# Passing from stage to stage on data's semaphores instead of block ends, in an eight-core chain of attention, experts and state space

**Profiler page.** The page is one execution under the profiler, slowest core; times in us unless marked ns, Lnnn a source line. Parts: engine busy times, 40 slices in busy tenths (PEclk is TensorE's granted clock), DMA queues, the critical chain, the costliest instruction groups (busy, mean ns, idle before and its releaser), DMA issues. The chain is left out here.

```text
span 372.1 us, 5896 instructions; the slowest of 8 cores (368.1 to 372.1 us)
## 1 busy us (share of the span) xinstructions
PE 341.7 (92%) x2110; PEld 170.8 (46%) x2110; DVE 245.6 (66%) x490; ACT 207.4 (56%) x463; POOL 130.4 (35%) x136
## 2 busy tenths in 40 slices
PE   4988798999999999899989999689999999999995
PEld 3654232232232333444434575455356765356763
DVE  0589897887477442579987347847678647768642
ACT  2661234464664776386657367332698472598463
POOL 4058444445200000008856002205765202855400
PEclk9999999999999999999999989999999999999999
DMA  7575991000000000467965000000130000120000
GB/s 166 159 198 130 288 320 34 1 2 1 0 2 0 3 0 0 153 219 223 284 235 186 0 2 1 2 0 0 31 70 4 2 1 0 30 65 8 2 3 28
DMA packets 9893, 26.52 MB, mean 71 GB/s; under 512 B 1596, under 2 KB 5180, under 8 KB 9084
## 3 DMA queue, kind: packets, MB, share of 16 engines
q1 hardware_dynamic: 9720, 26.01, 24.2%
q10 hardware_dynamic: 144, 0.13, 0.1%
HBM read 22.01 MB, written 2.95 MB: 67 GB/s over the span
## 5 line engine op out<-in xcount | busy, mean ns | idle before, releaser
L792 ACT ACTIVATE probs<-psum 128x512 f32<-128x512 f32 x64 | 37.6, 596 | 39.6 <-PE psum L612 34.7
L882 DVE TENSOR_REDUCE row_max<-psum 128x1 f32<-128x512 f32 x64 | 40.9, 683 | 11.8 <-PE psum L592 11.5
L1052 POOL TENSOR_TENSOR hidden_parts<-hidden_gated,hidden_parts 128x512 f16<-128x512 f32 x22 | 27.4, 1252 | 25.2 <-ACT hidden_parts L1136 25.2
L2130 ACT ACTIVATE l_probs<-psum,l_negmax,l_rq 128x128 f32<-128x128 f32 x64 | 28.5, 462 | 5.6 <-DVE l_negmax L2228 5.6
L1136 ACT ACTIVATE hidden_parts<-hidden_gated 128x512 f16<-128x512 f32 x32 | 19.3, 625 | 12.5 <-DVE hidden_gated L1229 10.0
L503 POOL TENSOR_TENSOR rot<-turned_halves 128x512 f32<-128x512 f32 x16 | 20.4, 1294 | 16.6 <-DVE turned_halves L876 16.6
L1825 POOL TENSOR_TENSOR l_probs<-l_probs,l_prob_inverse 128x256 f32<-128x256 f32 x32 | 18.9, 612 | 16.7 <-DVE l_prob_inverse L2233 16.7
L509 POOL TENSOR_TENSOR rot_lo<-rot,rot_hi 128x512 f16<-128x512 f32 x16 | 18.3, 1154 | 18.2 <-ACT rot_hi L785 18.2
L610 PE MATMUL psum<-rot_hi,angle_hi 128*128 128x512 f16 x64 | 24.6, 385 | 0.0
L611 PE MATMUL psum<-rot_lo,angle_hi 128*128 128x512 f16 x64 | 24.3, 379 | 0.0
L612 PE MATMUL psum<-rot_hi,angle_lo 128*128 128x512 f16 x64 | 24.3, 379 | 0.0
(11 more groups left out here) (349 smaller groups left out, 837.7 us busy)
## 6 DMA issues: line engine op xcount, KB each, us to landing
values<-gate_rows SPq DMA_DIRECT2D x10, 512.0 KB, 7.8
l_weights<-in_l_weights SPq DMA_DIRECT2D x2, 2075.5 KB, 13.7
keys<-in_keys SPq DMA_DIRECT2D x1, 2048.0 KB, 12.1
values<-in_values SPq DMA_DIRECT2D x1, 2048.0 KB, 19.2
values<-values SPq DMA_DIRECT2D x14, 128.0 KB, 2.3
l_consts<-in_l_consts SPq DMA_DIRECT2D x1, 1104.0 KB, 7.7
ss_weights<-in_ss_weights SPq DMA_DIRECT2D x1, 949.0 KB, 6.2
q_slots<-values SPq DMA_DIRECT2D x6, 128.0 KB, 4.1
```

Source lines behind the costliest of these rows:

```text
L792: nc.scalar.activation(probs[(4 * t + j) % 3][:, 2 * pair + rr], score_banks(t, j, pair)[rr], ACT.Exp, scale=SCALE).then_inc(exped, 1)
L882: nc.vector.tensor_reduce(row_max[:, k, pair, rr:rr + 1], rough_banks(u, k)[rr], AX_X, ALU.max).then_inc(maxed, 1)
L1052: nc.gpsimd.tensor_tensor(hg_parts[x % (BEHIND + 1)][:, 1], hg[x % BEHIND][:], hg_parts[x % (BEHIND + 1)][:, 0], ALU.subtract).then_inc(po ...
L2130: last = nc.scalar.activation(probs[u % 2][:, slot], score[u % 2][n][:, P * e:P * e + P], ACT.Exp, bias=negmax[u % 2][:, slot:slot + 1], s ...
```

**Old kernel.**

| | us |
|---|---|
| median of 3 runs | 373.9 (372.59 to 375.29) |
| the profiled execution, its own time | 373.87 |
| span of its slowest core (7) | 372.1 |
| spans of the eight cores | 368.1 to 372.1 |
| PE busy on core 7 | 341.7 (92% of the span) |
| DVE, ACT, POOL busy | 245.6, 207.4, 130.4 |

**Computes.**

```
x = LN(x + attn0(x))          # per-token mix; folded by the kernel into one linear map
x = LN(x + ffn0(x))           # relative attention (16 heads), then 32 experts, 4 chosen per token:
    src = x + attention(LN_affine(x)) @ wo
    x2  = LN(src) * g2 + b2
    prob = sigmoid(x2 @ sel_w);  top 4 of 32 -> gate
    out = src + sum_e gate_e * (relu(x2 @ keys_e) @ values_e)
x = LN(x + state_space(x))    # Mamba-like: B, C, z, dt, decay; here in its quadratic form
x = LN(x + local(x))          # two layers of windowed attention and a gated feed-forward
```

**Patch.** The attention, the experts and the state space become one Block. Each `phase_` function no longer opens a Block but returns its five engine programs, and `build` calls them one behind the other within one Block. The local stage keeps its own Block, and seam 3 keeps its two meetings.

In place of seams 1 and 2 stand these waits. The last turn's add counts on `norm.y` directly, so the `sem_inc` of DVE is gone; SP and POOL wait for `norm.y` at 2 before they start the experts' programs. A new semaphore `norm.done` is counted by L141's instruction; PE and POOL wait for it at 2 before the state space.

The semaphore numbers are cleared at other times. The attention's semaphores are split in two sets. SP clears the first set when `added` has reached 3 (the third of the four turns' adds), behind the issue of the experts' keys and values. It clears the second set at the end of its experts' program. After each it counts `cleared` up by one, and every engine waits for `cleared` at 1 before its experts' program and at 2 before its state-space program. The experts use the numbers of the first set, the state space those of the second. The numbers of experts and state space are cleared together at seam 3.

```diff
     def vector(self, dve, n, out):
         for p in range(2):
             dve.wait_ge(self.inverse, 2 * n + p + 1)
-            nc.vector.tensor_tensor(out[p], self.cent_ps[p], self.rstd[p], ALU.mult)
+            nc.vector.tensor_tensor(out[p], self.cent_ps[p], self.rstd[p], ALU.mult).then_inc(self.done, 1)
...
+def clear_semaphores(engine, sems):
+    nums, at = sorted({s.num for s in sems}), 0
+    while at < len(nums):
+        end = at
+        while end + 1 < len(nums) and nums[end + 1] == nums[end] + 1:
+            end += 1
+        engine.sem_clear(range(nums[at], nums[end] + 1))
+        at = end + 1
...
 # relative attention, SP, behind its last loads
             c.experts_load(sp, d)
+            sp.wait_ge(added, TURNS - 1)
+            clear_semaphores(sp, first_ph.sems)
+            sp.sem_inc(c.cleared, 1)
 # relative attention, DVE, add(t)
-    nc.vector.tensor_tensor(c.resid[:, cols], ..., o_ps, ALU.add).then_inc(added, 1)
+    nc.vector.tensor_tensor(c.resid[:, cols], ..., o_ps, ALU.add).then_inc(
+        added if t < TURNS - 1 else c.norm.y, 1)
...
 # experts
+    SP:   sp.wait_ge(norm.y, 2)      # ahead of the load of sel_w
+    POOL: pool.wait_ge(norm.y, 2)
-    DVE:  dve.sem_inc(norm.y, 2)
     SP:   c.local_consts.load(sp, d)
+          clear_semaphores(sp, c.used_late)
+          sp.sem_inc(c.cleared, 1)
 # state space
+    POOL: pool.wait_ge(c.norm.done, 2)
     PE:   pe.wait_ge(ss.here, 32)
+          pe.wait_ge(c.norm.done, 2)
...
+        with nc.Block() as block:
...
+            @block.tensor
+            def _(pe):
+                attention.tensor(pe)
+                pe.wait_ge(c.cleared, 1)
+                experts.tensor(pe)
+                pe.wait_ge(c.cleared, 2)
+                space.tensor(pe)
...
+        with nc.Block() as block:
+            @block.sync
+            def _(sp):
+                clear_semaphores(sp, experts_sems + space_sems)
```

More of the change, by code:

```diff
@@ L1 @@
 from contextlib import ExitStack
+from dataclasses import dataclass
 import numpy as np
@@ L154, in sem @@
         return s
[L156 to L171, removed]
     def sb(self, name, shape, dt=F32):
@@ new lines, in sync, with widen_gates @@
+        def sync(sp):
+            def widen_gates(pair):
+                first, slot = DIRECT[2 * pair], pair % GATE_SLOTS
+                if pair >= GATE_SLOTS:
+                    sp.wait_ge(gated, DIRECT[2 * (pair - GATE_SLOTS) + 1] + 1)
+                sp.dma_start(wide_gates[slot], gate_rows[first:first + 2].partition_broadcast(P)).then_inc(wide_here[slot], 16)
+            sp.wait_ge(norm.y, 2)
+            sp.dma_start(w[:], d["sel_w"]).then_inc(loaded, 16)
+            c.ss.load(sp, d)
+            c.local[0].load(sp, d)
+            sp.wait_ge(rows_ready, 1)
+            sp.dma_start(gate_rows, gate_rows_in[:]).then_inc(rows_written, 16)
+            sp.wait_ge(rows_written, 16)
+            for pair in range(PAIRS_AHEAD_OF_WEIGHTS):
+                widen_gates(pair)
+            c.local[1].load(sp, d)
+            for pair in range(PAIRS_AHEAD_OF_WEIGHTS, len(DIRECT) // 2):
+                widen_gates(pair)
+            c.local_consts.load(sp, d)
+            clear_semaphores(sp, c.used_late)
+            sp.sem_inc(c.cleared, 1)
@@ new lines, in gpsimd @@
+        def gpsimd(pool):
+            pool.wait_ge(norm.y, 2)
+            nc.gpsimd.memset(run_on[:], 1.0).then_inc(set_up, 1)
+            pool.wait_ge(set_up, 1)
+            nc.gpsimd.memset(run_on[:, :, 0:1], 0.0).then_inc(set_up, 1)
+            for x in range(NE):
+                if x not in LOW_ON_VECTOR:
+                    pool.wait_ge(high_ready, x + 1)
+                    nc.gpsimd.tensor_tensor(hg_parts[x % (BEHIND + 1)][:, 1], hg[x % BEHIND][:], hg_parts[x % (BEHIND + 1)][:, 0],
+                                            ALU.subtract).then_inc(pool_low, 1)
@@ new lines, in gpsimd @@
+        def gpsimd(pool):
+            pool.wait_ge(c.norm.done, 2)
+            nc.gpsimd.memset(one[:], 1.0).then_inc(set_up, 1)
+            nc.gpsimd.memset(ncs[:], 0.0).then_inc(set_up, 1)
+            pool.wait_ge(x_copied, 2)
+            pool.wait_ge(cc_ready, 1)
+            pool.wait_ge(prod_ready, 1)
+            nc.gpsimd.tensor_tensor(by_head(xc), by_head(xt[:]), per_head(cc[:]), ALU.mult).then_inc(xc_ready, 1)
+            pool.wait_ge(own_ready, 1)
+            nc.gpsimd.tensor_tensor(by_head(xd), by_head(xt[:]), per_head(own[:]), ALU.mult).then_inc(xd_ready, 1)
@@ L2472, in build @@
         c.stored = c.sem("stored")
-        phase_relative_attention(c, d)
+        c.used_early, c.used_late, c.cleared = [], [], c.sem("semaphores_cleared")
+        attention = phase_relative_attention(c, d)
         c.ss, c.local_consts = StateWeights(c), LocalConstants(c)
```

1842 lines of the change are left out of this document (916 added, 926 removed).

**Forecast.** PE is busy 92% of the span and core 7 sets the time, so only stretches where all engines stand still can gain. Sum: 0.74 + 0.59 - 0.07 = 1.26 us off 373.87, forecast 372.6 us, range 370.8 to 374.1.

**After the run.** The kernel needs nearly the same time, 0.42% less.

The changed kernel takes **372.09 us** in the median of 20 runs (370.88 to 374.24), against 373.75 us for the kernel before on the same chip. The ratio is 0.9958, with a 95% interval of 0.9945 to 0.9970: 1.57 us less. The forecast was 1.26 us less, and 372.6 us.

The account below looks back on a forecast made before the run.

Parts of the forecast that it names:

- Removed are the two meetings with the clearing between them: Seams 1 and 2: the change was said to remove these there, while seam 3 keeps its own.
- Seam 1: Attention to experts: sel_w's load issued 0.74 us earlier, lands last and sets the gain, 0.74 us (0.47 to 1.13).
- If it takes the same 3.42 us: Seam 1: sel_w's load, issued at 150.62, takes core 7's 3.42 us from issue to L1174 and lands at 154.04.
- the prediction's 1.13 us: Seam 1: the norm's chain gains 1.13 us, which sets the gain on cores where sel_w's load is quick.
- I carry the full 0.74: Experts: L1174's gain of 0.74 us is kept up to their end, with 0.47 as the lower end.
- Seam 2: Experts to state space: L1408 starts at 211.55 instead of 212.14, a gain of 0.59 us (0.32 to 0.64).
- 0.02 more for the second wait instruction on PE: Seam 2: PE's added wait for norm.done costs 0.02 us on top of a hand-over of 0.03.
- Seam 3: State space to local stage: SP also clears the experts' numbers, adding 0.07 us (0 to 0.14).
- Rival 1: State space: core 7's clock fall, 1.26 us, goes with PE's idle time at seam 2; time 371.35, chance 0.33.
- Rival 2: Seam 1: sel_w lands quickly on the slowest core, so the norm sets the gain; time 372.2 us, chance 0.10.
- Rival 3: Long Block: a late instruction refill stalls PE where it has work, about 3.42 us; time 376.0, chance 0.06.
- Rival 4: Seams: their time comes back, for instance by sel_w landing later as it is issued earlier; time 373.9, chance 0.06.

Follow-up runs that it names:

- e2: Kernel with only seam 2 closed, the attention in its own Block with a clearing Block behind it; ratio to the kernel before 0.9977.
- e5: Changed kernel with a Block per stage, so one meeting at each seam, clearings where the change puts them; ratio to the kernel before 0.9972.
- e10: Kernel before with all its seams, only the clearing behind the last stage and its meeting left out; 373.33 against 373.62 us, ratio 0.9995.
- e0: The changed kernel, unaltered, measured once more beside other runs; 371.41 us, ratio to the kernel before 0.9951.
- e1: Changed kernel with the state space in its own Block behind a clearing Block, so only seam 1 is closed; ratio to the kernel before 1.0002.
- e4: Changed kernel with two of four filling products at seam 2 taken out, so PE idles about 1.1 us there; 373.01 us, ratio to the kernel before 0.9990.
- e3: Changed kernel with sel_w in its own buffer, loaded in the attention, so nothing at seam 1 waits for it; 371.11 us, ratio to the kernel before 0.9944.

**Why the prediction was right or wrong.**

**The time** lay in its range, 0.3 us from the forecast by the ratio, and that closeness is in part luck: two terms were left out of the sum (the end, and the clock, which stood as a rival), and against them the largest term, seam 1, came short on the slowest core.

**The failed step: what is removed.** "Removed are the two meetings with the clearing between them", said of seams 1 and 2, and seam 3 "the change keeps". The fourth place, behind the last store, was missed: 0.41 us on every core. The text ahead of the prediction names that place ("A fourth pair stands at the program's end"), but neither its account of the change nor the sum follows it up. Like seam 2's, this gain is the same on all cores. Of the clearings I had read the two groups at seams 2 and 3; the same line's total, x8 with the last start at 371.8, shows the fourth.

**Seam 1, sized from one core.** The issue came 0.03 us after the add, as said. "If it takes the same 3.42 us" failed. The mean landing rose from 3.0 to 3.6 us (2.9 to 3.4 in the four kernels with a meeting at seam 1, 3.1 to 3.8 in the four without that issue the load right behind the add), and landings under 2 us, on 8 of 32 cores of the first four (before, e2, e5, e10), became 1 of 32 (after, e0, e1, e4). The mean core gained 0.66 up to L1185. What the slowest core gained is not settled: 0.05 us with 0.20 of error when seam 1 is closed alone (e1), 0.9 with 0.4 of error on top of seam 2 (e0 against e2). On the norm's side the prediction's 1.13 us was near: L1174 starts 3.81 us after the add on the cores of the kernel before where ACT comes last, and 2.79 where no load is waited for (e3), 1.02 less. Core 7's landing was taken for the slow core's fixed trait; which core is slow changes with the execution. The Trainium skill, in "DMA: Bandwidth & Descriptors", section "Anatomy of one DMA", has a fixed part of about 2.0 us, for a DMA that GpSimd issues; here SP issues, so the prediction's estimate by it was a loan from the other path. The later issue's 2.1 to 2.5 us come near it; the change's 3.0 to 4.8 us don't, and the measurement decides.

"I carry the full 0.74": of the mean's 0.66 at L1185, 0.58 stayed to L1250, near it, though the scatter between traces is as large as the difference. But e3 kept only 0.38 of 0.84, so what is gained at L1185 is partly waited for later. Core 2 of the change shows how (ACT's waits: total, times, longest):

```profile
ACT l_weights L1711 <- DMA l_weights<-in_l_weights: 1.7, 1, 1.7
```

**Seam 2, 0.49 for 0.59.** PE starts 0.15 us behind the norm, not 0.05. The term that failed is the "0.02 more for the second wait instruction on PE". Where PE's matmul comes straight behind DVE in the trace of the change it takes 0.06 us (L1095 behind L1234, L687 behind L886). Here the wait for `norm.done` is an instruction of its own, on core 2:

```profile
L1419 PEldq EVENT_SEMAPHORE  x1: 51/51/51, 212.6 to 212.6; - x1
```

It starts 0.04 us after the norm, the weight load follows 0.08 us behind its start and the matmul 0.03 later. That all of the meetings' time went, and not half, is right: two meetings with a clearing cost over 0.6 us, and PE starts 0.15 us behind the norm without them.

**Seam 3, +0.04 for +0.07**, right. The clearings, on core 2 of the change:

```profile
L164 SPq EVENT_SEMAPHORE_RANGE_CLEAR  x1: 87/87/87, 135.7 to 135.7; - x1
...
L164 SPq EVENT_SEMAPHORE_RANGE_CLEAR  x1: 96/96/96, 195.6 to 195.6; - x1
...
L164 SPq EVENT_SEMAPHORE_RANGE_CLEAR  x2: 67/96/125, 249.6 to 249.7; - x2
```

The first two stand 14 and 17 us ahead of their seams, as said, and cost nothing.

**Rival 1, the clock: true, and smaller in the mean.** The traces show two kinds of falls in the state space. One comes 2.2 to 2.7 us behind its first matmul and costs 1.6 us. It is on 1 of 8 cores in each of the three kernels where PE is idle for 0.70 to 0.90 us at seam 2 (before, e1, e10), on 2 of 8 at 1.07 us (e4), and on none of 80 cores in the ten kernels with 0.22 to 0.54 us. The other comes 17 to 23 us behind the first matmul and costs 0.1 to 0.5. It is in every kernel, on 15 of 32 cores of the first four and 22 of the 80. The mean of the state space follows: 36.22 to 36.31 us up to 0.54 us of idle time, 36.54 to 36.55 at 0.70 to 0.90, 36.78 at 1.07. Over all runs, 52 to 63% of cores of the kernel before have a mean granted clock under 0.9965, and 28 and 19% in the two sets of the change; e1 has 57%, e4 50%, e2 39%. In the profiled executions it gave the mean core 0.25 us and core 7 1.6 (37.79 to 36.19).

The prediction's 1.26 us for the fall was too low, since core 3, its yardstick, had a later fall of its own (stretch of the kernel before):

```profile
234.00:238.00 4.00, 3.76 (x26) 2.72 (x28) 3.73 (x10) 2.05 (x5) 0.00 (x0) 0.57 0.00 0
```

Its 36.53 us hold 0.35 for it. "The idle time alone doesn't decide" was right as well: 27 of the 32 cores with the long idle time have no fall right behind it. The forecast and rival 1 were priced as alternatives; they are terms of one sum, the clock's with a chance on each core.

The Trainium skill, in "TensorE: Matmul & The Clock Gate", section "Part 1: The HAM clock gate", says that the monitor runs free of the kernel. That falls come on some cores of an execution only, two of eight in e4 at this place, agrees with it.

**Rival 2** is not seen: quick landings grew rarer. **Rival 3**: no refill of instructions stalled the long Block; PE's longest wait put down to "issue" is 1.2 us at the same place in both kernels (L615, L627). **Rival 4** is true in part, at seam 1, by the very mechanism it named: the landing takes longer, in the mean, when the load goes out earlier.

**The sum that would have served:** 0.42 (end) + 0.49 (seam 2) + 0.25 (clock, mean) + 0.58 (seam 1, mean) - 0.04 = 1.70 us for the mean core; the local stage's 0.04 is left out. With seam 1 at 0.05, as for e1's slowest, it is 1.17. The measured 1.57 lies between; the second measurement's ratio gives 1.8, in an interval of 1.1 to 2.5.

**Open.** What holds the early load up. On most cores of the change SP's issue of one of the loads behind sel_w takes 1 to 2 us instead of 0.43. SP's queue on core 0 of the change:

```profile
149.31 0.34 SPq L1045 DMA_DIRECT2D sel_w<-in_sel_w  x1
...
150.18 1.94 SPq L1298 DMA_DIRECT2D ss_picks<-in_ss_picks  x1
...
152.16 0.43 SPq L1697 DMA_DIRECT2D l_weights<-in_l_weights  x1
```

The stall ends 2.3 to 2.8 us after the add in the change, 2.3 to 2.9 with sel_w out 1 us later, and 3.2 to 3.9 in the kernel before, where the load goes out at 0.77. The two cores of the change without it, 2 and 5, are those with the longest landings, 4.8 and 4.2 us, and in e1 the four without it have 4.1 to 4.7 us against 3.0 to 3.4 on the others; the change once more has one core against this, without a stall and landed in 2.3. In e3, which issues the same loads there but not sel_w, no issue takes over 0.43 us. So the stall seems to come with the small load; what joins them, no run took apart.

**What to carry to other kernels.**

List what a removed helper did at every place it ran, the end of the program included, by the total count of its line in the trace; a cost behind the last store is the surest gain. Where the slowest of eight cores sets the time, a gain that all cores share (a meeting of 0.32 us, the end) and one that lies on the slow cores (a fall of the clock) count in full. A gain ahead of a wait for a DMA is uncertain (here between nothing and 0.9 us for the slowest core): taking the small load off the seam made the start of L1186 the same on every core, which issuing it sooner did not. Short idle times of PE cost more than their length where a fall of the clock can follow, so price the fall as a term with its chance.

**What was not expected of the hardware.**

A DMA's landing depended on when it was issued: 1.9 to 4.8 us at 0.03 us behind the add (32 cores of four kernels), 2.1 to 2.5 at 1.0 us (seven cores, one 3.4). PE's idle time of 0.70 to 1.07 us at a seam was followed by a fall of the clock on 5 of 32 cores, one of 0.22 to 0.54 us on none of 80, and one fall there cost 1.6 us of a 36.2 us stage. A meeting of the engines costs 0.32 us by itself, and a second one with 69 ns of clearing ahead of it about as much again, 0.33 to 0.37. A wait that is an instruction of its own on PE costs 0.1 us where PE starts behind it.
